# A reset product moved between two halves of a scan, and transform products split into column pairs

### What does this kernel compute?

```python
x = x + conv3x3(_gn(x), weight) + bias
x = x + scan(_gn(x))                # over the 64 columns of each image
x = x + L2(_gn(x))                  # rfft2, mix channels on 16 x 16 modes, irfft2
x = x + L3(_gn(x)) + bias           # rfftn, mix channels on all 64 x 33 modes, irfftn

def _cell(prev_col, cur_col, ...):  # one step of the scan
    pad = jnp.pad(prev_col, ((0, 0), (1, 1), (0, 0)))
    x = jnp.concatenate([pad[:, :-2], pad[:, 1:-1], pad[:, 2:]], axis=-1)
    i_vals = jnp.einsum('bhk,ok->bho', x, weight_ih) + bias_ih
    h_vals = jnp.einsum('bhc,oc->bho', cur_col, weight_hh) + bias_hh
    ...
    r = jax.nn.sigmoid(r_i + r_h)
    z = jax.nn.sigmoid(z_i + z_h)
    n = jnp.tanh(n_i + r * n_h)
    return n * z + cur_col * (1.0 - z)
```

### Which lines change?

VectorE's work of a step is cut into three functions. The new order is: half 0's reset product, candidate input, keep and mix; half 1's reset product; half 0's state; half 1's candidate input, keep and mix; half 1's state. On ScalarE the copy of half 1's state from the step before stands ahead of half 0's update gate instead of behind it. In the transforms each product with 128 stationary columns becomes two products with 64 stationary columns and the same moving data, which write the two halves of the PSUM partitions. The transposes stay as they are.

```diff
--- before.py
+++ after.py
@@ -626,6 +626,12 @@
                 for _ in range(n):
                     mm(psum[:, 4, 0:P], data, data, start=True, stop=True)
 
+            def in_two(out, stationary, moving):
+
+                for o in (slice(0, P // 2), slice(P // 2, P)):
+                    last = mm(out[o], stationary[:, o], moving, start=True, stop=True)
+                return last
+
             def sum0_of(lo, n, need):
 
                 pe.wait_ge(stat0, need)
@@ -767,9 +773,8 @@
                         pe.wait_ge(w_act, j * 12 + 2 * (k - 3))
                         pe.wait_ge(w_dve, j * 12 + 2 * (k - 3))
                     for c in range(6 * k, min(6 * k + 6, C)):
-                        last = mm(psum[:, (c // 3 + 4) % 8, 4 * PADK * (c % 3):4 * PADK * (c % 3) + 4 * PADK],
-                                  bw[:, :, c // 2, c % 2], cm["fw"],
-                                  start=True, stop=True)
+                        last = in_two(psum[:, (c // 3 + 4) % 8, 4 * PADK * (c % 3):4 * PADK * (c % 3) + 4 * PADK],
+                                      bw[:, :, c // 2, c % 2], cm["fw"])
                     last.then_inc(w_done, 1)
 
             def over_h(j, last_group=False):
@@ -783,8 +788,10 @@
                         else:
                             pe.wait_ge(t_act, j * 6 + (7 + BY_ACT.index(n)))
                     for b in range(GB):
-                        last = mm(psum[:, n, 2 * H * b:2 * H * b + 2 * H], bh[:, b, n % 2, 4 * (n // 2):4 * (n // 2) + 4], cm["fh"],
-                                  start=True, stop=True)
+                        k4, e = 4 * (n // 2), n % 2
+                        for i, half in enumerate((slice(k4, k4 + 2), slice(k4 + 2, k4 + 4))):
+                            last = mm(psum[P // 2 * i:P // 2 * (i + 1), n, 2 * H * b:2 * H * b + 2 * H], bh[:, b, e, half],
+                                      cm["fh"], start=True, stop=True)
                     last.then_inc(h_done, 1)
                 if last_group:
                     pe.wait_ge(h_act, j * 6 + 2)
@@ -906,8 +913,7 @@
                     if not first:
                         pe.wait_ge(image_done, j * 16 + (2 * n - 14))
                     for i in range(4):
-                        last = mm(psum[:, n, P * i:P * i + P], kh[:, :, 2 * n + i // 2, i % 2], cm["ih"],
-                                  start=True, stop=True)
+                        last = in_two(psum[:, n, P * i:P * i + P], kh[:, :, 2 * n + i // 2, i % 2], cm["ih"])
                     last.then_inc(b_done, 1)
                 if not last_group:
                     back_transposes(j + 1, False)
@@ -922,7 +928,7 @@
                     for i in range(2):
                         for x_ in range(2):
                             at_ = 256 * i + 128 * x_
-                            last = mm(psum[:, n, at_:at_ + 128], kwv[:, x_, n, i], cm["iw"], start=True, stop=True)
+                            last = in_two(psum[:, n, at_:at_ + 128], kwv[:, x_, n, i], cm["iw"])
                     last.then_inc(c_done, 1)
 
             back_transposes(0, True)
@@ -1030,8 +1036,8 @@
 
             def scan_step(w):
                 reset_gate(0, w)
+                state_edges(1, w - 1)
                 update_gate(0, w)
-                state_edges(1, w - 1)
                 candidate(0, w)
                 reset_gate(1, w)
                 update_gate(1, w)
@@ -1338,10 +1344,12 @@
                     dve.wait_ge(columns_ready, B)
                 v.tensor_copy(state[h], columns[:, h * HB:h * HB + HB]).then_inc(state_ready[h], 1)
 
-            def new_state(h, w):
+            def reset_product(h, w):
                 dve.wait_ge(r_gate[h], w)
                 dve.wait_ge(h_sum[h], w)
                 v.tensor_tensor(pre1[h], gr[h], psum[:, 4 * h + 3, 0:HB], ALU.mult).then_inc(reset_done[h], 1)
+
+            def mixed(h, w):
                 dve.wait_ge(reset_done[h], w)
                 dve.wait_ge(n_sum[h], w)
                 v.scalar_tensor_tensor(out=pre2[h], in0=psum[:, 4 * h + 2, 0:HB], scalar=bias_s[:, 2:3], in1=pre1[h],
@@ -1353,16 +1361,25 @@
                                        op0=ALU.subtract, op1=ALU.mult).then_inc(keep_ready[h], 1)
                 dve.wait_ge(n_gate[h], w)
                 v.tensor_tensor(mix[h], gn[h], gz[h], ALU.mult).then_inc(mix_ready[h], 1)
+
+            def new_state(h, w):
                 dve.wait_ge(mix_ready[h], w)
                 dve.wait_ge(keep_ready[h], w)
                 dve.wait_ge(added[h], w)
                 dve.wait_ge(sedge_ready[h], w)
                 v.tensor_tensor(state[h], mix[h], keep[h], ALU.subtract).then_inc(state_ready[h], 1)
 
+            def step(w):
+                reset_product(0, w)
+                mixed(0, w)
+                reset_product(1, w)
+                new_state(0, w)
+                mixed(1, w)
+                new_state(1, w)
+
             with dve.Fori(0, (W - 1) // 3) as i:
                 for k in range(3):
-                    for h in range(2):
-                        new_state(h, i * 3 + (k + 1))
+                    step(i * 3 + (k + 1))
 
 
             dve.wait_ge(added[0], W)
```

### Where does the old version spend its time?

The page is one execution under the profiler, slowest core; times in us unless marked ns, Lnnn a source line. Parts: engine busy times, 40 slices in busy tenths (PEclk is TensorE's granted clock), DMA queues, the critical chain, the costliest instruction groups (busy, mean ns, idle before and its releaser), DMA issues.

```text
span 595.9 us, 26842 instructions
## 1 busy us (share of the span) xinstructions
PE 539.8 (91%) x10404; PEld 429.0 (72%) x10404; DVE 492.0 (83%) x1273; ACT 396.7 (67%) x897; POOL 311.3 (52%) x425
## 2 busy tenths in 40 slices
PE   3999999699999999999999999988889778999996
PEld 2333333477777777777777999987577667899995
DVE  7778977479989898989898787798899999377876
ACT  3445879767777776777778966676378966756441
POOL 7665654156666666666665302035799799121000
PEclk9999999899999999999999999999999997999999
DMA  6900000011111111111113100003158775003324
GB/s 226 383 6 0 2 2 4 14 39 44 40 40 44 38 41 44 36 44 40 40 44 103 50 2 0 0 2 85 60 151 248 213 227 158 31 1 142 141 123 159
DMA packets 21284, 45.69 MB, mean 77 GB/s; under 512 B 5104, under 2 KB 15600, under 8 KB 20352
## 3 DMA queue, kind: packets, MB, share of 16 engines
q1 hardware_dynamic: 20160, 44.97, 24.2%
q10 hardware_dynamic: 672, 0.15, 0.1%
q0 software_dynamic: 416, 0.07, 0.1%
HBM read 28.53 MB, written 8.39 MB: 62 GB/s over the span
## 4 chain that ended last, share of the span: by engine, by line
DVE 40%; PE 36%; issue 14%; ACT 6%; DVEq 2%; DMA 1%; SPq 0%; ACTq 0%
PE psum L655 8%; DVE spec L1352 8%; DVE work L338 7%; DVE spec L1344 6%; DVE spec L1355 5%; PE psum L770 5%; PE psum L909 5%; PE psum L925 5%; PE psum L786 4%; DVE small L1237 3%; PE psum L898 3%; PE psum L754 2%; ACT work L295 2%; PE psum L828 2%; DVE spec L1347 2%
## 5 line engine op out<-in xcount | busy, mean ns | idle before, releaser
L690 PE MATMUL psum<-spec,matrices 128*32 128x128 f32 x3024 | 110.0, 279 | 14.4 <-ACT spec L1016 7.5
L690 PEld LDWEIGHTS psum<-spec,matrices 128*32 128x32 f32 x3024 | 76.5, 110 | 46.6 <-ACT spec L1016 46.5
L531 POOL TENSOR_TENSOR spec<-spec 64x128 f32<-64x128 f32 x126 | 70.6, 560 | 72.1 <-DVE spec L1355 72.1
L697 PE MATMUL psum<-spec,matrices 128*32 128x128 f32 x3024 | 107.4, 274 | 0.7 <-DMA spec<-work 0.6
L697 PEld LDWEIGHTS psum<-spec,matrices 128*32 128x32 f32 x3024 | 85.6, 111 | 3.7 <-issue 3.6
L828 PE MATMUL psum<-work 128*32 128x128 f32 x2368 | 74.8, 281 | 14.8 <-ACT work L350 10.2
L655 PE MATMUL psum<-spec,matrices 128*64 128x512 f32 x384 | 86.4, 607 | 1.1 <-ACT spec L950 1.1
L828 PEld LDWEIGHTS psum<-work 128*32 128x32 f32 x2368 | 65.7, 113 | 23.7 <-issue 22.2
L338 DVE TENSOR_TENSOR work<-spec,psum 32x512 f32<-32x512 f32 x108 | 73.5, 681 | 3.8 <-PE psum L828 0.5
L509 POOL TENSOR_SCALAR spec<-image,small 32x960 f32<-32x960 f32 (+1 forms) x48 | 55.5, 1157 | 34.6 <-PE psum L655 22.0
L525 POOL TENSOR_TENSOR image<-image,spec 128x128 f32 (+1 forms) x128 | 69.4, 542 | 0.0
(11 more groups left out here) (154 smaller groups left out, 935.5 us busy)
## 6 DMA issues: line engine op xcount, KB each, us to landing
work<-w_dram SPq DMA_DIRECT2D x33, 512.0 KB, 4.2
spec<-work SPq DMA_DIRECT2D x124, 64.0 KB, 1.9
image<-x_dram SPq DMA_DIRECT2D x3, 2048.0 KB, 11.7
out_dram<-image SPq DMA_DIRECT2D x3, 2048.0 KB, 6.3
image<-x_dram SPq DMA_DIRECT2D x4, 512.0 KB, 5.8
work<-w_dram SPq DMA_DIRECT2D x1, 2048.0 KB, 7.7
out_dram<-image SPq DMA_DIRECT2D x4, 512.0 KB, 2.9
kept<-const_dram SPq DMA_DIRECT2D x1, 192.0 KB, 5.5
```

Of the source, the lines that this page charges most:

```text
L531: nc.gpsimd.tensor_tensor(straddled(h, ROWS_01, 0), *of, ALU.subtract).then_inc(lower_ready[h], 1)
L690: last = mm(psum[QUARTERS[hm], 4 * h + g, 0:HB], sv[:, g, QUARTERS[hm]], moving[hm], start=starts, stop=True)
L697: last = mm(psum[q, 4 * h + g, 0:HB], sv[:, 3 + g, q], e, start=True, stop=stops)
```

### How fast was the old version?

| | |
|---|---|
| time, median of 3 runs | 596.94 us (596.35 to 597.09) |
| the profiled execution's own time | 597.76 us |
| its span | 595.9 us |
| PE busy | 539.8 us, 91% |
| DVE busy | 492.0 us, 83% |
| ACT busy | 396.7 us, 67% |
| POOL busy | 311.3 us, 52% |
| chain that ended last | DVE 40%, PE 36%, issue 14%, ACT 6% |

### What was predicted before the run?

The prediction took VectorE to pace the scan before, half 0's loop after, and TensorE to be the transforms' chain. From 597 us it took 5.7 for the scan and 1.3 for the transforms: 590.0 us, range 580 to 599.

### Did it help?

The kernel now needs 0.7% more time.

| | before | after |
|---|---|---|
| time, median | 597.09 us (5 runs) | 600.91 us (5 runs, 600.54 to 601.74) |
| ratio to before | | 1.007, 95% interval 1.0058 to 1.0083 |
| span of the profiled execution | 595.9 us | 599.8 us |
| stretch of 64 us in the scan | 1912 matmul instructions, 3.21 us a step | 1824, 3.37 us a step |
| a middle phase of a transform | 7.54 us | 7.14 us |

The kernel became 4 us slower. The two traces show where. The forward transform's first long piece of the chain begins at 323.22 us before and at 331.82 after, 8.6 us later. The way back begins 7.2 us later (512.99 and 520.20 us), and the end is 3.9 us later. So the scan lost 8.5 us, the forward transform with the mixing behind it gained 1.4, and the way back gained 3.3.

What follows compares the result with a forecast made beforehand.

Steps and rivals of the forecast that it cites:

- VectorE sets the pace before, 3.10 us a step and 3.21 with the loop's end: Scan before the change: VectorE takes 1.55 us a half, 3.10 a step; the loop's end every third step makes 3.21.
- VectorE's order alone then allows 2.88 us, but half 0's own loop takes over: Scan after the change: VectorE's order would allow 2.88 us a step, but half 0's longer loop needs 3.12 us.
- 0.43 us from half 0's mix to its subtraction, 1.36 from there to its next reset gate, about 0.1 less by ScalarE's order: Pieces of half 0's loop in the scan: 0.43 and 1.36 us, with ScalarE's earlier state copy saving about 0.1 us.
- the rest of that sum: Half 0's scan loop, other pieces: 1.01 us to the mix, 0.28 for the gate, about 0.04 more.
- the predicted 5.7: Scan's gain in us: 3.12 us a step against 3.21, over 63 steps.
- ScalarE delays the update gate and so the mix: Scan, rival: ScalarE waits for half 1's state, 0.15 us a step; with slower pairs 601 us; chance of slower 0.19.
- 2 ns off each of about 1024 products, 2 us at most likely: Transforms on TensorE: pairs overlap and save 2 ns on each of about 1024 short products, 2 us at most likely.
- The sum itself: Whole kernel: 597 less 5.7 for the scan and 1.3 for the transforms, 590 us.

### Why was the prediction wrong?

The prediction was 590.0 us (580 to 599) with a chance of 0.68 for faster; measured were 600.91 us, a ratio of 1.007 (1.0058 to 1.0083). Outright: in the new order VectorE's subtraction that makes half 0's state starts 0.46 us behind its mix, just behind GpSimd's shifted copy of the same half (0.36 us), and waits until that is done. It takes about 0.5 us instead of 0.29 in nearly all of the 63 steps (0.52 on average), on the loop that now sets the step. With that copy cut to an eighth and every order and wait kept, the kernel took 588.30 us. The scan's change cost 8.2 us, the transforms' pairs won 4.7.

- **"VectorE sets the pace before, 3.10 us a step and 3.21 with the loop's end": right in the main.** The chain of the kernel before runs through VectorE. But part of its 1.01 us from reset product to mix was already a wait for GpSimd: `keep` took 0.47 us and ended 0.15 us after GpSimd's addition to the image. And VectorE's order wasn't alone: with GpSimd's copy cut to an eighth and the order of before, half 1's `keep` fell to 0.36 us, but its mix still started only when ScalarE's tanh was done, and a step stayed at 3.21 us.
- **"VectorE's order alone then allows 2.88 us, but half 0's own loop takes over": right in kind.** VectorE's busy time in 64 us fell from 58.26 to 53.18 us while steps became longer. Much of that is `keep`, which no longer meets GpSimd's addition to the image (median 279 ns instead of 465); the waits for state and gates set the step.
- **"0.43 us from half 0's mix to its subtraction, 1.36 from there to its next reset gate, about 0.1 less by ScalarE's order": this is the step that failed.** It took the subtraction's 0.29 us from the old order as fixed, which puts the wait for GpSimd at nothing. In the timeline after, half 0's loop reads: mix to subtraction 0.46 us (predicted 0.43), subtraction to reset gate 1.39 (1.26), gate to reset product 0.33 (0.32), product to mix 1.07 (1.01). That is 3.25 us instead of 3.02, and 3.37 instead of 3.12 with the loop's end, which makes every third step longer. The subtraction itself is 0.21 us longer (0.50 against 0.29). The piece that begins with it is only 0.13 us longer than predicted, because ScalarE's new order gave back more than the 0.1 us assumed: with the copy cut to an eighth and all else as changed, the same piece took 1.17 us (240.63 to 241.80). So the missing term was the meeting with GpSimd. From the first subtraction to the last the scan took 210.3 us with the whole copy and 196.5 us with the cut one, 0.22 us a step, and the kernel's time differs by 12.6 us. It was readable beforehand: the copy stood 0.04 us behind the subtraction in the old timeline (241.81 against 241.77 us), and the change moved the subtraction by 0.1 us.
- **That the rest of that sum came out is partly luck.** With the cut copy half 0's loop took 3.03 us (0.40, 1.22, 0.33 and 1.08) against the predicted 3.02, and the count gives 3.13 us a step against 3.12. Pieces that are too long and too short cancel there. With the copy cut in both orders, the new order gained 3.6 us (591.91 to 588.30), not the predicted 5.7.
- **"ScalarE delays the update gate and so the mix": it happens, but takes a small part.** `keep` waits for that gate for 0.20 us in some steps, and from reset product to mix it is 0.06 us longer than predicted. Putting ScalarE's order back alone left the kernel at 601.68 us. There half 1's reset gate came late, and with it the reset product and half 0's subtraction behind it; in 43 of 63 steps that subtraction started so near the copy's end or behind it that it took at most 0.33 us, and the step was as long all the same (3.38 us). So the meeting is what the whole change lost by, but an order with little of it can lose as much by another path.
- **"2 ns off each of about 1024 products, 2 us at most likely": right in direction, too small.** The sum itself took only 1.3 us of these 2, for no given reason, though the convolution's pairs, at 109 ns per 128 columns against 118, pointed to more. A product's instruction fell from 118 ns (7.54 us for 64) to 112 ns (7.14 us for 64 pairs), 6 ns over 768 instructions of the phases with 128 moving columns; the phases with 136 fell by only 0.17 us each, and the transposes between them became 0.15 to 0.2 us slower (3.49 to 3.65, 3.60 to 3.80 us). The pairs alone gave 592.71 us against 597.40 for the kernel before beside it, 4.7 us. I compared widths, and the reason was the step between columns: full-width products that read neighbouring columns took 7.15 us a phase and the kernel 592.89 us.

The Trainium skill, page "SBUF — State Buffer", section "Who interferes with whom", says that a VectorE instruction with two inputs in SBUF contends with a GpSimd instruction that reads SBUF, and that the order of issue decides which of the two is blocked. On which VectorE operations wait, the traces agree. The subtraction and `keep` have both inputs in SBUF and are the ones that stretch (the subtraction to 0.46 to 0.57 us, `keep` to 0.36 to 0.90 us, where they take 0.28 to 0.29 alone). The reset product and the mix have one input in PSUM and keep their 0.28 to 0.29 us (the mix at most 293 ns in 126 cases), even where the product starts inside the copy (243.89 us, the copy from 243.73 to 244.29). So the 0.04 us between subtraction and copy decided who paid. On the order of issue they agree with one exception: a `keep` that started at 241.51 us waited not only for the copy ahead of it but also for GpSimd's addition, which started 0.20 us after `keep`.

One attempt at a cure failed for the same reason. Holding GpSimd's copy back until half 1's reset product was done gave half 0's subtraction its 0.28 us, but the copy then met half 1's `keep`, which took 0.90 us, and the kernel took 605.04 us, steps of 3.44 us. Whether an order exists in which neither meets the copy, with the whole copy kept, was not tried.

### What carries over to other kernels?

Where two engines that block one another run an operation each off the same event, the old timeline holds only for its own order: before moving one of them, list what runs on the other in the 0.5 us around its new place, and price the wait to that operation's end. An operation that already takes longer than its kind (here `keep`, 0.47 us instead of 0.28) shows such a wait in the old trace. A gain of VectorE's order counts only up to the longest loop through the other engines, and that loop should be summed with the durations that the new overlaps will give. A suspected meeting is tested best by shortening the partner and keeping every wait; moving it can bring a new meeting that hides the answer.

### What did the runs show of the hardware?

- A VectorE operation that comes second waits for the end of GpSimd's; it doesn't share its speed. Whether the subtraction started 0.03 us or 0.10 us after the copy, it ended 0.15 us after the copy's end (242.68 against 242.53 us, 245.93 against 245.78 us). With the copy at 0.22 us it ended 0.14 us after it (244.26 against 244.12 us), and `keep` behind two GpSimd operations in a row 0.15 us after the second (242.41 against 242.26 us). A subtraction that started 0.10 us before the copy's end took its 0.28 us and ended 0.18 us behind it (245.91 against 245.73 us). `keep` (update gate and column) and the addition (image and state) read nothing in common, so it isn't two reads of the same data.
- Where VectorE was first, GpSimd paid less: its copy took 0.56 us instead of 0.45, though 0.24 us of it lie beside the subtraction (243.73 to 243.97 us). GpSimd's spans are rough, so the size of this part is uncertain.
- Full-width f32 products whose stationary matrix is every second column took 118 ns an instruction at 128 moving columns. With neighbouring columns, or in pairs of 64 columns with the same step, it was 112 ns. The mean span of a weight load barely moved with the step (196 to 192 ns in the phases of the way back), so that span doesn't show all of the cost; the length of the phase does.
- Pairs make the full-width transposes that follow them slower: 3.80 us instead of 3.60 for 32 of them on the way back, which neighbouring columns at full width (3.60 us) did not.
